# Running the end of the query stage and the start of feed-forward in one block

### What does this kernel compute?

```python
# x (16, 256, 128); 16 heads of 64, 64 random features
h = layernorm(x) * (1 + ca) + sa
q = einsum('bnd,dhk->bnhk', h, Wq); k, v likewise
qf = ratio * (exp(dash_q - diag_q - max_over_m) + 1e-6)      # dash = (q * dn) @ proj.T
kf = ratio * (exp(dash_k - diag_k - global_max) + 1e-6)
kv = einsum('bnhm,bnhd->bhmd', kf, v)
attn = einsum('bnhm,bhmd->bnhd', qf, kv) / einsum('bnhm,bhm->bnh', qf, kf.sum(1))
out1 = layernorm(h + einsum('bnhd,hdo->bno', attn, Wo)) * g1 + b1_
y = layernorm(out1 + elu(out1 @ W1 + b1) @ W2 + b2) * g2 + b2_
x = x + ga * y
h2 = layernorm(x) * (1 + cb) + sb
q2 = batchnorm(h2 @ w_q)      # product keys: top 8 of 32 x 32, 8 heads, 1024 experts
x = x + gb * experts(h2, q2)
```

### Which lines change?

Both stages become functions that return one body for each engine, and one block runs them. The seven bank groups are named once and used by both (pF is K, pA is D0, pX are E0 and E1, pXf is D1, pC is S, pY is O), with waits for the query stage's last use of each. Query iterations 32 to 36 run together with feed-forward's 0 to 4. On TensorE the feed-forward step comes first in each pair, on the other engines the query step. The query stage's tiles are now kept apart from feed-forward's weights, and the six loads of weights are issued within the query stage, after batch 9's key sums and once 14 tiles are out. The memset of h2 moves to iteration 3 of feed-forward.

```diff
+def queries_stage(nc, w, tiles, banks, t, ks_rows):
...
+    def sync(sp, load_ffn):
...
+        for b in range(BATCH):
+            wait_free(sp, weighed, b, per=2 * JT)
+            sp.dma_start(ksb[:, b % 2, :], rows[b:b + 1, :].broadcast_to([P, HM])).then_inc(ksb_loaded[b % 2], 16)
+            if b == SUMS_USED + 2:
+                sp.wait_ge(out_ready, SUMS_USED * JT)
+                load_ffn(sp)
...
+def ffn_stage(nc, w, s, banks, t, io, queries):
...
+    pF = banks["K"][:].rearrange("p a (f s) -> p (a f) s", s=SEQ)
+    pA = banks["D0"]
+    pY = banks["O"][:].rearrange("p (a j d) -> p a j d", a=2, j=JT)
+    pX = [banks[f"E{i}"][:, 0:SEQ].rearrange("p (j d) -> p j d", j=JT) for i in range(2)]
+    pXf = banks["D1"][:].rearrange("p (k d) -> p k d", d=D)
+    pC = banks["S"][:].rearrange("p (k d) -> p k d", d=D)
...
+        def normalise_x1(b):
...
+            dve.wait_ge(queries["x1_deviation"], b + 1)
...
+        def keep_o1(b):
...
+                if b == 0:
+                    act.wait_ge(queries["dash_ready"], 2 * TILES)
...
+        def second(b, j):
...
+                if b == 0:
+                    pe.wait_ge(queries["qn_kept"], 2 * TILES)
...
+        def turn_first(b):
...
+                if b == 0:
+                    pe.wait_ge(queries["arg_ready"], 2 * TILES)
+                turn(0, b, pA)
+
+        def body(it, par, pair):
...
+            b = it - FIRST
+            if inside(b, BATCH):
+                pe.wait_ge(o1_split, b + 1)
+                if b == 0:
+                    pe.wait_ge(queries["q_squared"], 2 * TILES)
...
+            for k in weights_at(it):
+                pe.wait_ge(loaded, 96)
+                if k == 0:
+                    pe.wait_ge(queries["kv_kept"], 2 * BATCH)
...
+def queries_ffn_phase(nc, w, tiles, io, ks_rows):
...
+        ENDS = TILES + 5
...
         @block.vector
         def _(dve):
...
+            queries = qry["vector"](dve)
+            for step in its(0, TILES):
+                queries(*step)
+            feed_forward, last = ffn["vector"](dve)
+            for step, ahead in zip(its(TILES, ENDS), its(0, ENDS)):
+                queries(*step)
+                feed_forward(*ahead)
+            for step in its(ENDS - TILES, BATCH + 6):
+                feed_forward(*step)
+            last()
...
         @block.tensor
         def _(pe):
...
+            queries, feed_forward = qry["tensor"](pe), ffn["tensor"](pe)
+            for step in its(0, TILES):
+                queries(*step)
+            for step, ahead in zip(its(TILES, ENDS), its(0, ENDS)):
+                feed_forward(*ahead)
+                queries(*step)
+            for step in its(ENDS - TILES, BATCH + 9):
+                feed_forward(*step)
```

More of the change, by code:

```diff
@@ L49 @@
 RND = 12582912.0
+SUMS_USED = 7
 LOW = 32
@@ L843, in _ @@
                 body(it, it % 2, it // 2)
-def queries_phase(nc, w, ks_rows):
-    with ExitStack() as ctx:
[L850 to L884, removed]
@@ new lines, in query_tiles @@
+def query_tiles(t):
+    return dict(
+        gmax=t.sb("gmax", [P, 2]),
+        ksb=t.sb("ksb", [P, 2, HM]),
+        weigh=t.sb("weigh", [P, HM]),
+        wsum=t.sb("wsum", [P, HEADS, M // 2 + 1]),
+        kst=t.sb("kst", [P, BATCH, HEADS]),
+        den=t.sb("den", [P, HEADS]),
+        sq=t.sb("sq", [P, 2, 512]),
+        st6=t.sb("st6", [P, 2, 6]),
+        ve=t.sb("ve", [P, JT]),
+        shift=t.sb("shift", [P, 2, HEADS // 2, DH // 2 + 1]),
+        off=t.sb("off", [P, 2, HEADS // 2]),
+        qf=t.sb("qf", [P, 3, HM]),
+        qn=t.sb("qn", [P, 2, HM]),
+        qnT=t.sb("qnT", [P, PAIRS, P]),
+    )
@@ new lines, in queries_stage, with vector, largest, offset @@
+def queries_stage(nc, w, tiles, banks, t, ks_rows):
+    gmax, ksb, weigh, wsum, kst, den, sq, st6, ve, shift, off, qf, qn, qnT = (
+        tiles[n] for n in "gmax ksb weigh wsum kst den sq st6 ve shift off qf qn qnT".split())
+    sc, ks, ehs = w["cmax"], w["ksum"], w["hsum"]
+    gs = w["G"]
+    kv = w["G"][:].rearrange("p b (q d) -> p b q d", d=D)
+    pK = [banks["K"][:, u, :] for u in range(2)]
+    pD = [banks[f"D{u}"] for u in range(2)]
+    pE = [banks[f"E{u}"][:].rearrange("p (q o) -> p q o", o=P) for u in range(2)]
+    pS = banks["S"][:].rearrange("p (q o) -> p q o", o=P)
+    pO = banks["O"][:].rearrange("p (a o) -> p a o", a=2)
+    pre, sc_ready, ks_turned, tot_ready, kst_kept = (t.sem(n) for n in ("pre", "sc_ready", "ks_turned", "tot_ready", "kst_kept"))
+    ks_stored, ksb_loaded = t.sem("ks_stored"), [t.sem(f"ksb_loaded{i}") for i in range(2)]
+    (q_ready, q_squared, sq_halved, dash_ready, dash_max, off_ready, arg_ready, exp_ready) = (
+        t.sem(n) for n in ("q_ready", "q_squared", "sq_halved", "dash_ready", "dash_max", "off_ready", "arg_ready", "exp_ready"))
+    (weighed, w_halved, den_ready, rden_ready, qn_ready, qn_turned, qn_kept) = (
+        t.sem(n) for n in ("weighed", "w_halved", "den_ready", "rden_ready", "qn_ready", "qn_turned", "qn_kept"))
+    (gs_ready, kv_ready, kv_kept, out_ready, out_kept) = (
+        t.sem(n) for n in ("gs_ready", "kv_ready", "kv_kept", "out_ready", "out_kept"))
+    x1_stats, x1_agg, x1_variance, x1_deviation = (t.sem(n) for n in ("x1_stats", "x1_agg", "x1_variance", "x1_deviation"))
+    ident = w["ident"]
+    KST_MADE = 9
+    ksd = weigh[:, 0:2 * BATCH * PAIRS].rearrange("p (k a) -> p k a", a=2)
+    ksT = weigh[:, 2 * BATCH * PAIRS:2 * BATCH * PAIRS + P]
+    def sync(sp, load_ffn):
+        sp.wait_ge(pre, 5)
+        sp.dma_start(ks_rows, ksT).then_inc(ks_stored, 16)
+        sp.wait_ge(ks_stored, 16)
+        rows = ks_rows.rearrange("(b q) p -> b (q p)", q=PAIRS)
+        for b in range(BATCH):
[4 more added lines that the diff above has]
+                load_ffn(sp)
+    def vector(dve):
+        c = Chain(dve, pre)
+        c.link(nc.vector.tensor_reduce(gmax[:, 0:1], w["cmax"][:], AX.X, MAX))
+        nc.vector.tensor_scalar(ehs[:], ehs[:], EPS_KERN, None, MUL)
+        c.wait()
+        c.link(nc.vector.tensor_scalar(gmax[:, 1:2], gmax[:, 0:1], -1.0, None, MUL))
+        dve.wait_ge(sc_ready, 1)
+        dve.wait_ge(ks_turned, 1)
+        c.link(nc.vector.tensor_tensor(ks[:], pO[:, 0, 0:P].rearrange("p (b q) -> p b q", q=PAIRS), bc(sc[:], 2, PAIRS), MUL))
+        c.wait()
+        c.link(nc.vector.tensor_scalar(ks[:], ks[:], SEQ * EPS_KERN, None, ADD))
+        dve.wait_ge(ks_turned, 2)
+        c.link(nc.vector.tensor_copy(ksT, pO[:, 0, 0:P]))
+        c.link(nc.vector.memset(ksd, 0.0))
+        c.wait()
+        for a in range(2):
+            r = slice(a * M, (a + 1) * M)
+            c.link(nc.vector.tensor_copy(ksd[r, :, a], ks[r, :, :].rearrange("p b q -> p (b q)")))
+        assert c.k == 8
+        dve.wait_ge(tot_ready, 1)
+        c.link(nc.vector.tensor_scalar(kst[:].rearrange("p b h -> p (b h)"), pS.rearrange("p q o -> p (q o)")[:, 0:BATCH * HEADS],
+                                       EPS_KERN, None, MUL))
+        assert c.k == KST_MADE
+        def largest(n, u):
+            k = n * 2 + u
+            dve.wait_ge(dash_ready, k + 1)
+            wait_free(dve, off_ready, k)
+            nc.vector.tensor_reduce(shift[:, u, :, DH // 2], pD[u][:].rearrange("p (h m) -> p h m", m=M), AX.X, MAX).then_inc(dash_max, 1)
+        def offset(n, u):
+            k = n * 2 + u
+            heads = qf[:, n % 3, u * 512:(u + 1) * 512].rearrange("p (h m) -> p h m", m=M)
+            dve.wait_ge(sq_halved, k + 1)
+            dve.wait_ge(dash_max, k + 1)
+            wait_free(dve, arg_ready, k)
+            nc.vector.tensor_reduce(off[:, u, :], shift[:, u, :, :], AX.X, ADD).then_inc(off_ready, 1)
+            dve.wait_ge(off_ready, k + 1)
+            wait_free(dve, weighed, n, depth=3)
+            wait_free(dve, qn_ready, n, depth=3)
+            nc.vector.tensor_tensor(heads, pD[u][:].rearrange("p (h m) -> p h m", m=M), bc(off[:, u, :], 2, M), SUB).then_inc(arg_ready, 1)
+        def normalise(n):
+            dve.wait_ge(w_halved, n * 2 + 2)
+            dve.wait_ge(kst_kept, n // JT + 1)
+            wait_free(dve, qn_ready, n, depth=1)
+            nc.vector.tensor_reduce(den[:], wsum[:], AX.X, ADD).then_inc(den_ready, 1)
+            dve.wait_ge(den_ready, n + 1)
+            nc.vector.reciprocal(den[:], den[:]).then_inc(rden_ready, 1)
+            dve.wait_ge(rden_ready, n + 1)
+            wait_free(dve, qn_turned, n, per=2)
+            nc.vector.scalar_tensor_tensor(qn[:, n % 2, :].rearrange("p (h m) -> p h m", m=M),
+                                           qf[:, n % 3, :].rearrange("p (h m) -> p h m", m=M), EPS_KERN,
+                                           bc(den[:], 2, M), ADD, MUL).then_inc(qn_ready, 1)
+        def add_attention(n):
+            dve.wait_ge(out_ready, n + 1)
+            nc.vector.tensor_tensor(x1_of(w, n), pO[:, 0, 0:D], x1_of(w, n), ADD).then_inc(out_kept, 1)
+        def statistics(n):
+            dve.wait_ge(out_kept, n + 1)
+            wait_free(dve, x1_agg, n)
```

(196 more changed lines are left out.)

797 lines of the change are left out of this document (287 added, 510 removed).

### What does the profiler show before the change?

One profiled execution on the slowest core, in us unless ns is written; L12 is line 12 of the kernel. 1 busy time (PEld: TensorE's weight loads), 2 busy tenths in 40 slices (PEclk: granted clock), 3 DMA queues, 4 the chain that ended last, 5 costly groups with the idle time before them and its releaser, 6 DMA issues. The chain is left out here.

```text
span 692.7 us, 12773 instructions; the slowest of 8 cores (685.6 to 692.7 us)
## 1 busy us (share of the span) xinstructions
PE 599.9 (87%) x4079; PEld 469.4 (68%) x4079; DVE 524.6 (76%) x1490; ACT 379.4 (55%) x733; POOL 462.7 (67%) x563
## 2 busy tenths in 40 slices
PE   5999999999997899999999999758999978836667
PEld 4765556566645688788877888648888867404567
DVE  3677877777754889888888888747988863589964
ACT  3575577676753565655656556536777743123321
POOL 3357666767642889999999999922788642347770
PEclk9899999999997899999999999988999999655555
DMA  8200000000001001111101001030000000000000
GB/s 225 74 2 1 2 0 2 2 0 1 2 0 66 31 31 32 47 46 33 32 30 58 36 33 32 1 119 19 1 1 1 1 2 1 1 0 1 5 5 9
DMA packets 12577, 17.12 MB, mean 25 GB/s; under 512 B 2096, under 2 KB 9184, under 8 KB 12384
## 3 DMA queue, kind: packets, MB, share of 16 engines
q1 hardware_dynamic: 12512, 16.32, 7.8%
HBM read 15.92 MB, written 0.33 MB: 23 GB/s over the span
## 5 line engine op out<-in xcount | busy, mean ns | idle before, releaser
L1012 POOL TENSOR_TENSOR qry_weigh<-qry_qf,qry_ksb 128x512 f32<-128x512 f32 x64 | 95.7, 1495 | 0.2 <-POOL qry_wsum L1016 0.2
L520 POOL TENSOR_TENSOR key_half<-key_sq 128x256 f32<-128x256 f32 x64 | 46.9, 733 | 60.6 <-ACT key_sq L759 60.6
L1057 ACT ACTIVATE qry_qf<-qry_qf 128x512 f32<-128x512 f32 x64 | 40.2, 628 | 83.6 <-DVE qry_qf L945 83.6
L1163 PEld LDWEIGHTS qry_pO<-w_G,qry_qnT 128*128 128x128 f32 x512 | 61.9, 191 | 6.8 <-ACT qry_qnT L1081 4.3
L1163 PE MATMUL qry_pO<-w_G,qry_qnT 128*128 128x128 f32 x512 | 62.6, 275 | 3.5 <-ACT qry_qnT L1081 3.5
L1016 POOL TENSOR_TENSOR qry_wsum<-qry_weigh 128x256 f32<-128x256 f32 x64 | 61.5, 961 | 5.0
L655 PE MATMUL key_pG<-key_arg,w_h 128*128 128x512 f32 x128 | 60.0, 593 | 1.7 <-ACT key_arg L765 1.7
L1004 POOL TENSOR_TENSOR qry_shift<-qry_sq 128x256 f32<-128x256 f32 x64 | 46.9, 732 | 21.8 <-ACT qry_sq L1051 12.3
L366 DVE TENSOR_REDUCE key_rmax<-key_pD 128x1 f32<-128x512 f32 x64 | 43.9, 685 | 18.8 <-PE key_pD L88 18.7
L957 DVE SCALAR_TENSOR_TENSOR qry_qn<-qry_qf,qry_den 128x1024 f32<-128x1024 f32 x32 | 51.9, 1622 | 1.1
L383 DVE TENSOR_TENSOR key_arg<-key_pD,key_diag 128x512 f32<-128x512 f32 x64 | 44.3, 692 | 2.2
(11 more groups left out here) (311 smaller groups left out, 1785.4 us busy)
## 6 DMA issues: line engine op xcount, KB each, us to landing
qry_ksb<-ks_rows SPq DMA_DIRECT2D x16, 512.0 KB, 3.8
w_wq<-in_L_ffn_w_q SPq DMA_DIRECT2D x1, 1024.0 KB, 8.8
w_x<-in_L_attn_x SPq DMA_DIRECT2D x1, 768.0 KB, 11.2
w_G<-in_L_attn_Wk SPq DMA_DIRECT2D x1, 512.0 KB, 3.4
w_G<-in_L_attn_Wq SPq DMA_DIRECT2D x1, 512.0 KB, 7.3
w_G<-in_L_attn_Wv SPq DMA_DIRECT2D x1, 512.0 KB, 10.0
w_G<-in_L_attn_Wo SPq DMA_DIRECT2D x1, 512.0 KB, 11.8
w_down<-in_L_ffn_down_embed SPq DMA_DIRECT2D x1, 512.0 KB, 6.6
```

Of the source, the lines that this page charges most:

```text
L520: nc.gpsimd.tensor_tensor(half[:, u, :, :], heads[:, :, 0:DH // 2], heads[:, :, DH // 2:DH], ADD).then_inc(sq_halved, 1)
L1012: nc.gpsimd.tensor_tensor(weigh[:, cols], qf[:, n % 3, cols], ksb[:, b % 2, cols], MUL).then_inc(weighed, 1)
L1163: last = nc.tensor.matmul(pO[:, 0, 0:D], qnT[:, p, :], kv[:, b, p, :], start=(p == 0), stop=(p == PAIRS - 1))
```

### What were the times without the change?

| | |
|---|---|
| time, median of 3 | 694.1 us (693.39 to 731.32) |
| profiled execution | 694.5 us, span 692.7 us (core 6) |
| PE / PEld busy | 599.9 us (87%) / 469.4 us |
| DVE / ACT / POOL busy | 524.6 / 379.4 / 462.7 us |
| query stage's last instructions | to about 457.8 us of the span |

### What was predicted before the run?

Latency, no engine, was taken to bound the seam: the third product near 466.2 instead of 471.45 us gains 5.2 us, the full clock perhaps 0.5 more, and the rest shifts along; 688.5 us predicted, from 684 to 692.5.

### Did it help?

The edit saved 1.4% of the run time.

The changed kernel takes 683.74 us (median of 4, 683.55 to 687.28) against 694.43 us before on the same chip: ratio 0.9863, 95% interval 0.9822 to 0.9904, 10.7 us less where 5.9 us was forecast, and 0.3 us below the forecast's range of 684 to 692.5.

A forecast was written before the change was run, and what follows sets the result against it.

The forecast's parts named there:

- no engine bounds the seam, its latency does: Query tail and feed-forward start: latency is the bound, with TensorE working only 1.23 of 5 us in 455 to 460.
- the chain up to the third product: Seam, from last query argument through feed-forward's first two rounds: third product near 466.2 us instead of 471.45, 5.2 us gained.
- the 9 us won at the first product: Feed-forward's start: first product at 452.2 us instead of 461.3, after GpSimd's last key sum, a deviation and the split.
- the chain that the two stages share through ScalarE: Overlapped iterations: product, query transposes, their copy, keeping o1 and z, about 6.4 us; gives back almost half of 9 us.
- The stall that was named as the danger: Overlapped iterations: in-order TensorE stalls behind feed-forward's waits, 9 to 10 us each; third product near 473, end about 696 us.
- the order on TensorE as the price: Overlapped iterations: the overlap is not free, as the carried steps stand in front on TensorE; no separate size given.
- later iterations keep their pace: Feed-forward behind its third product: pace unchanged, the rest of the kernel only shifts by the third product's gain.
- may give 0.5 more: Around feed-forward's third product: the full clock there may add 0.5 us to the 5.2 us gained.

### Why the forecast had the direction and missed the size

**What caused the gain.** From the last query argument to the end of feed-forward the kernel before took 137.4 us and the changed one 129.0 us, in the mean over eight cores. Three things make up these 8.5 us. *The half clock:* before, TensorE idled between the two stages, its clock was then at half for 10 to 17 us on every core, and with TensorE kept busy by transposes the same kernel took 133.7 us on the three cores that kept the full clock from there on, 3.8 us less. *The block boundary and the late weight loads:* with both stages in one block, still in sequence, and the loads issued early, it took 131.0 us on the five cores that kept the full clock, 2.7 us less again. *The overlap itself:* the last 2.0 us. The overlap also keeps TensorE busy, and by that it secures the clock: the same sequence took 134.3 to 135.7 us on the three cores, of the same execution, that lost the clock for 10 us, while all eight cores of the changed kernel took 129.0 us. Against the sequence as it ran, 132.5 us in the mean of eight cores, overlapping the stages gave 3.5 us. These stretches come from one execution of each kernel. The spans of all cores over more executions give the same order: 687.9 us before, 685.4 in sequence with early loads, 683.7 with TensorE kept busy as well, 681.8 with the stages overlapped.

**Right: no engine bounds the seam, its latency does.** The forecast said that the query stage's tail and feed-forward's start are chains with idle engines. The busy times of the two kernels are within 1.1% (TensorE 599.9 and 593.5 us), and in the 15.65 us between its last query output and the third product TensorE had worked 7.59 us.

**Close, by two misses that cancel: the chain up to the third product.** The third product (the first matmuls of feed-forward's third batch) was forecast 23.3 us after the last query argument; it measured 22.8 us, against 28.55 before on the core whose rows were used. The first product was forecast 9.3 us after it and came at 10.2: the turn, 16 small matmuls for kv and the transposes ran at half clock at 442 to 448 us, behind a wait of 3.32 us for VectorE. The rounds behind it took 5.75 and 6.82 us where 6.4 and 7.6 were forecast. Almost half of the 9 us won at the first product was to be given back in the chain that the two stages share through ScalarE; of 8.2 us, 2.4 were. The stall that was named as the danger, 9 to 10 us for each shared iteration, did not come.

**Wrong in its cause: the order on TensorE as the price.** The forecast called the overlap "not free" because feed-forward's step stands in front on TensorE. With the query step in front instead the stretch grew from 129.0 to 132.1 us. TensorE then waited 3.57 us for ScalarE's copy ahead of the last query output, with the second product behind it, and on seven of eight cores the clock fell in or just behind that time; on the core that kept it the stretch was 130.1 us. So the order costs nothing and saves 1.1 us by itself and about 2 us by the clock. That the given-back part comes from the chain shared through ScalarE is argued from the rows; no run takes that chain apart.

**The step that failed: what the clock is worth.** The forecast held that "later iterations keep their pace" behind the third product, and that the full clock "may give 0.5 more". The 0.5 had no row behind it. Within one execution of the sequence with early loads, 10.2 us of half clock behind the query stage cost 2.7 us at the third product, 3.4 us of it ahead of the first product 0.6, and 3.4 us near 560 us about 1.5 over the stretch. In the kernel before, TensorE kept busy was worth 3.8 us on the cores that kept the clock. So the term is five to eight times what it was put at. The later iterations did not keep their pace either: over eight cores the third product came 6.7 us earlier, the fourth 7.8 us, since before five cores were at half clock for 17 us, past the third product. A matmul of 256 columns in the first product took 0.41 us there and 0.28 us in the changed kernel. The last 0.7 us are four cores that before lost the clock again near 565 us.

**The row that misled.** The forecast moved one core, the slowest, and its third product at 28.55 us was the earliest of the eight; the mean was 29.4 us. That core was the slowest for what lay ahead of the seam: its last query argument came at 442.90 us where the mean was 439.8. The three cores with such late arguments are those whose clock was also low for 3.4 to 6.8 us at 30 us and for 14 to 17 us between 204 and 239 us of the span, where no edit reaches.

**Does it add?** At the third product it does not. Its start, in us after the last query argument: 28.6 to 30.0 before (mean 29.4); 27.1 to 27.7 (mean 27.5) with the clock alone kept, then waiting 0.8 to 1.4 us for the loads; 27.4 to 28.0 (mean 27.8) with boundary and load wait gone and the half clock still there; 24.7 with all of them gone; 22.8 with the overlap as well. Alone, clock and boundary with loads give 2.0 and 1.6 us, together 4.7. Over the whole stretch they nearly add: 3.8 us for the clock alone, 2.4 us for boundary and loads where the clock fell, 6.5 us together.

**The metric, and luck.** The time is that of the slowest of eight cores. Of the 10.9 us between the two profiled spans, 8.4 lie in the stretch, 2.0 ahead of it, in stages that no edit touches, and 0.5 behind it. The spread between cores, 7.1 us before and 2.1 after, is partly chance: another execution of the changed kernel had 7.0 us, and two on another chip 6.0 and 6.6 us. There the mean core span was 687.9 us before and 681.8 after, 6.1 us, and the time fell by 6.0 us. That this stands so near the 5.9 us forecast is luck in part, as the term for the clock was far too small. Behind the stretch 0.8 us were given back: from the end of feed-forward to its last copy the fold takes 16.4 us on two cores of the changed kernel and 17.3 to 17.8 us on the six whose clock was halved for 3.4 us in its first part, where before it took 16.0 to 17.0. How much of the 10.7 us between the measured times is chance stays open, and so does why the other chip gave 6: of the kernel before no trace was taken there.

### What carries over to other kernels?

Behind a seam in which TensorE waits, read the granted clock of each core before adding up the chain: a few microseconds of idle time here were followed by 10 to 17 us at half speed, and that cost 3 to 4 us, more than the 2.0 us that the overlap itself gained. When several limits lie side by side at a seam, test them in pairs as well: here two of them alone gave 2.0 and 1.6 us at the third product and together 4.7. With two pipelines on an in-order engine, try first the order in which one's work fills the other's wait. Read the same stretch on all cores and in the mean: the slowest core carries delays from elsewhere.

### What did the runs show of the hardware?

The same program, in the same execution, keeps the clock on some cores and loses it on others: 1.00 on core 1 and 0.74 on core 3 between 452 and 472 us, in the sequence with early loads, though TensorE had idled 1.51 us on both ahead of the first turn of feed-forward (at 452.57 and 453.32 us) and waited in the same places behind it. Core 3 had lost it once before, for 3.4 us at 441 us; core 2, which lost it too, had not. A forecast for the slowest of eight cores should take the bad case. The Trainium skill, "TensorE: Matmul & The Clock Gate", Part 1, says that the throttled state is the default and activity releases it, and that the point of change varies from run to run; the traces agree, with levels of 0.50 and 1.00 at the seam.

Transposes of the identity kept the clock up here: in the kernel before with 64 of them at the seam, five cores stayed at 1.00 from 452 to 472 us and the others, which waited longest for the loads, had 0.89 to 0.96. The row below is core 1, with TensorE busy 18.18 of 20 us; without the transposes core 6 had 0.80. The Trainium skill, "TensorE: Matmul & The Clock Gate", Part 4, says of transposes in TensorE's transpose mode that the full clock does not engage for them. These are 4-byte transposes recorded as MATMUL between real products, so the runs do not settle what a stretch of transposes alone does, but as fillers between products they were enough.

```profile
452.00:472.00 20.00, 18.18 (x150) 16.65 (x148) 12.79 (x33) 12.77 (x26) 3.95 (x6) 1.00 0.39 120
```
